# A vision tower on one core: the order of VectorE's steps in the attention slot and after the convolution's first groups

## What was changed

VectorE's program is reordered in two places; no instruction is added or removed. In the slot the values' low part is taken after the key's two products and ahead of both query products, where it stood between the two query products. The four steps that prepare constants (two casts, a sum and its doubling), with the wait for the constants' transfer, stood ahead of the first group's normalising product `scale1(0)`; they now follow `scale1(1)`, in the loop's turn for group 2. The slot that is written out by hand for the fourth head pair of group 0 keeps its order.

```diff
@@ VectorE, after the bias steps
-                dve.wait_ge(const_in, 32)
-                nc.vector.tensor_copy(headrows[:, :], const[:, C_HEADROWS:C_HEADROWS + 128]).then_inc(wprep, 1)
-                nc.vector.tensor_copy(heads_r[:, :], const[:, C_HEADS:C_HEADS + 128]).then_inc(wprep, 1)
-                nc.vector.tensor_reduce(b2_sum, vec[:, V_B2:V_B2 + EXPERTS], AX_X, ALU.add).then_inc(wprep, 1)
-                dve.wait_ge(wprep, 6)
-                nc.vector.tensor_scalar(b2_sum, b2_sum, 2.0, None, ALU.mult).then_inc(wprep, 1)
-
                 def scale1(g):
...
+                def late_constants():
+                    dve.wait_ge(const_in, 32)
+                    nc.vector.tensor_copy(headrows[:, :], const[:, C_HEADROWS:C_HEADROWS + 128]).then_inc(wprep, 1)
+                    nc.vector.tensor_copy(heads_r[:, :], const[:, C_HEADS:C_HEADS + 128]).then_inc(wprep, 1)
+                    nc.vector.tensor_reduce(b2_sum, vec[:, V_B2:V_B2 + EXPERTS], AX_X, ALU.add).then_inc(wprep, 1)
+                    dve.wait_ge(wprep, 6)
+                    nc.vector.tensor_scalar(b2_sum, b2_sum, 2.0, None, ALU.mult).then_inc(wprep, 1)
@@ slot(g, j, odd)
                         rope(g, j, K, COS)
-                        rope(g, j, Q, SIN)
                     if exists(g) and exists(v_item(g, j, odd)):
                         low_values(*v_item(g, j, odd))
                     if exists(g):
+                        rope(g, j, Q, SIN)
                         rope(g, j, Q, COS)
@@ for g in range(2, GROUPS)
                     scale1(g - 1)
+                    if g == 2:
+                        late_constants()
```

## What the kernel has to compute

```python
# convolution tokens
y = conv(concat(x, shifted x), conv_w) + conv_b               # 64 x 49 x 128
h = ((y - mean) * rsqrt(var + 1e-3) * gamma + beta) @ dense_w + dense_b
# attention on layernorm(h)
xn = rms_norm(x, gamma)
q, k, v = split(xn @ w_qkv)
q, k = rope(q), rope(k)            # x * cos + rot(x) * sin, rot swaps neighbours
h = h + softmax(q @ k.T * 64 ** -0.5) @ v @ w_out
# feed forward on layernorm(h): top_p are the two largest router probabilities, normalised
for i in range(2):
    hid = gelu((x * top_p[i]) @ W1[e] + b1[e])                # all 8 experts e
    out = out + sum over e of hid @ W2[e] + b2_sum
h = h + out
```

## Where the time went without the edit

| | before |
|---|---|
| median of 3 runs | 627.05 us (625.35 to 629.68) |
| the profiled execution: time, span | 635.62 us, 633.6 us |
| mean granted TensorE clock | 0.97 |
| TensorE matmul busy | 584.9 us (92%) |
| VectorE busy | 494.8 us (78%) |
| ScalarE busy | 434.1 us (69%) |
| GpSimd busy | 460.6 us (73%) |

### One profiled run, no edit

The page is one execution under the profiler, slowest core; times in us unless marked ns, Lnnn a source line. Parts: engine busy times, 40 slices in busy tenths (PEclk is TensorE's granted clock), DMA queues, the critical chain, the costliest instruction groups (busy, mean ns, idle before and its releaser), DMA issues.

```text
span 633.6 us, 16756 instructions
## 1 busy us (share of the span) xinstructions
PE 584.9 (92%) x5894; PEld 451.9 (71%) x5967; DVE 494.8 (78%) x776; ACT 434.1 (69%) x688; POOL 460.6 (73%) x443
## 2 busy tenths in 40 slices
PE   2779999899999999999888899999999999999997
PEld 1445657778787777776666687878878787887885
DVE  4214356677878778786589999999999999999995
ACT  0136547556656466565588888888888888887885
POOL 0036077787867667686065998989989898998996
PEclk9979999799989989898989999999999999999999
DMA  8968661111111112121210000000000000000000
GB/s 197 227 179 220 186 163 66 63 64 70 66 54 66 55 63 69 54 73 35 81 54 1 2 14 1 14 1 1 13 0 13 0 0 13 0 13 0 14 1 13
DMA packets 19833, 35.09 MB, mean 55 GB/s; under 512 B 3372, under 2 KB 13220, under 8 KB 19772
## 3 DMA queue, kind: packets, MB, share of 16 engines
q1 hardware_dynamic: 19052, 32.92, 17.8%
q10 hardware_dynamic: 720, 1.32, 0.8%
HBM read 19.78 MB, written 1.61 MB: 34 GB/s over the span
## 4 chain that ended last, share of the span: by engine, by line
PE 31%; issue 8%; DVE 6%; ACT 3%; POOL 2%; DMA 1%; POOLq 0%; DVEq 0%; ACTq 0%
PE psum L1205 12%; PE psum L1184 5%; PE psum L1186 5%; PE psum L1185 5%; DVE scaled L1270 4%; POOL hidden L1419 2%; PE psum L1198 2%; DVE hidden_lo L1286 2%; ACT act_out L1355 1%; PE psum L1200 1%; PE psum L1199 1%; DMA w_sb<-in_w 1%; ACT L1355 0%; DVE f_hi L1261 0%; DVE weight_diag L324 0%
## 5 line engine op out<-in xcount | busy, mean ns | idle before, releaser
L1419 POOL TENSOR_TENSOR hidden<-act_out 128x392 f32<-128x392 f32 x256 | 276.2, 1097 | 51.0 <-ACT act_out L1355 44.9
L1355 ACT ACTIVATE act_out<-scaled,vec 128x784 f32<-128x784 f32 x256 | 237.6, 946 | 46.2 <-DVE scaled L1270 22.4
L1270 DVE TENSOR_TENSOR scaled<-psum,scales 128x784 f32<-128x784 f32 x256 | 243.5, 969 | 13.8 <-PE psum L1186 8.3
L1205 PE MATMUL psum<-hidden,w_sb 128*128 128x392 f32 x384 | 157.9, 494 | 0.0
L1184 PE MATMUL psum<-f_hi,w_hi 128*128 (+1 forms) x256 | 144.6, 565 | 1.9 <-DVE f_lo L1263 1.3
L792 POOL TENSOR_TENSOR early<-early,swapped 128x392 f32<-128x392 f32 x64 | 68.8, 1076 | 41.1 <-DMA swapped<-early 40.3
L1186 PE MATMUL psum<-f_hi,w_lo 128*128 (+1 forms) x256 | 87.4, 341 | 0.0
L1185 PE MATMUL psum<-f_lo,w_hi 128*128 (+1 forms) x256 | 87.3, 341 | 0.0
L655 DVE TENSOR_TENSOR early<-psum,const 128x392 f32<-128x392 f32 x128 | 68.1, 558 | 20.5 <-PE psum L891 13.3
L1205 PEld LDWEIGHTS psum<-hidden,w_sb 128*128 128x128 f32 x384 | 70.9, 190 | 0.8
L1184 PEld LDWEIGHTS psum<-f_hi,w_hi 128*128 128x128 f32 x256 | 48.4, 189 | 30.2 <-DVE f_lo L1263 2.0
(11 more groups left out here) (163 smaller groups left out, 1203.8 us busy)
## 6 DMA issues: line engine op xcount, KB each, us to landing
swapped<-early SPq DMA_DIRECT2D x128, 98.0 KB, 2.0
patch<-in_patches SPq DMA_DIRECT2D x32, 367.5 KB, 4.8
scales<-in_w SPq DMA_DIRECT2D x8, 256.0 KB, 5.2
w_sb<-in_w SPq DMA_DIRECT2D x8, 256.0 KB, 4.4
early<-in_inner_w SPq DMA_DIRECT2D x3, 600.0 KB, 8.0
out<-result SPq DMA_DIRECT2D x8, 196.0 KB, 1.9
scales<-in_w_qkv ACTq DMA_DIRECT2D x1, 768.0 KB, 9.4
wo_sb<-in_w_out ACTq DMA_DIRECT2D x1, 256.0 KB, 8.8
```

What stands on the lines that cost most here:

```text
L1205: pe.matmul(to, w2_sb[:, c, :], hidden[:, c % HIDDEN, :], start=(c == 0), stop=False).then_inc(down_done, 1)
L1270: nc.vector.tensor_tensor(scaled[:, c % DEPTH, :].rearrange("p (i t) -> p i t", i=2), psum[:, c % DEPTH, 0:T].unsqueeze(1).broadcast_to([1 ...
L1355: nc.scalar.activation(act_out[:, c % DEPTH, :], scaled[:, c % DEPTH, :], ACT.Gelu, bias=vec[:, V_B1 + c:V_B1 + c + 1]).then_inc(gelu_done, 1)
L1419: nc.gpsimd.tensor_tensor(hidden[:, c % HIDDEN, :], act_out[:, c % DEPTH, 0:T], act_out[:, c % DEPTH, T:2 * T], ALU.add).then_inc(hidden_d ...
```

## A guess before measuring

The prediction took TensorE's idle stop in the convolution and its scores' waits for the values' low part in the attention slots as bounds: 627.05 - 6.9 - 3.3 = 616.9 us, between 611.5 and 621.5.

## On the chip

New time over old: 0.987, so faster.

| | before | after |
|---|---|---|
| median on the same chip | 628.37 us (4 runs) | 623.51 us (619.09 to 624.91, 4 runs) |
| ratio, after to before | | 0.987 (95% interval 0.982 to 0.992) |
| the profiled execution: time, span | 635.62 us, 633.6 us | 624.91 us, 622.9 us |
| mean granted TensorE clock | 0.97 | 0.982 |
| TensorE matmul busy | 584.9 us | 579.8 us (93%) |

The ratio is a gain of 1.3%, or 8.2 us of the 627.05 us that the prediction started from, where 10.2 us were forecast; 627.05 x 0.987 = 618.9 us, while the median of these runs, 623.51 us, lies 2 us above the range given.

A forecast was written before the change was run, and what follows sets the result against it.

The forecast's parts named there:

- The convolution's term: Convolution stage: TensorE's 6.0 us wait goes, up to 2.4 us of clock returns, less 1.5 us of new waits: -6.9 us.
- The slot's term: Attention slots: half of the 6.6 us that TensorE's scores wait for the values' low part goes, -3.3 us.
- The way to the other side: Attention slots: query's row swap ends GpSimd's wait in all 29, each 0.68 us longer: 639.9 us; slower by over 1%: 0.04.

## Afterwards

### Why the prediction was right in its direction and wrong in part of its sum

**The cause.** Most of the gain comes from four small constant steps that no longer stand, with their wait for a transfer, ahead of the first group's normalising product. The product's factor was ready at 26.09 us, the product started at 35.13, and TensorE stood idle for 6.00 us of that; after the change the product starts 0.03 us behind its factor and the idle time is gone. With the constants' move alone the kernel took 626.11 us beside 634.83 us (ratio 0.9854, interval 0.979 to 0.992), as much as with the whole change (0.987 and 0.9875 in two measurements). The times alone do not single it out, as a kernel with the wait left in and filled with matmuls on constants had a ratio of 0.9881 (0.9785 to 0.9977); the traces do, where 5.9 of the 8.2 us are won by the end of this part of the convolution. The ready product stood behind a cast that comes earlier in VectorE's program for 8.5 us (26.09 to 34.58). The Trainium skill says of VectorE's queue that it is strictly first in, first out (TensorE: Matmul & The Clock Gate, section "Architectural detail: the array is 16× 32×32, not 1× 128×128"), and the trace agrees.

**The convolution's term was right in mechanism and nearly in size.** The prediction added 6.0 us of wait and up to 2.4 us of clock, and took off 1.5 us for patches still in flight: -6.9 us. The end of this part of the convolution is marked by ScalarE's first high part of x. It started at 56.28, 53.97 and 55.27 us in three traces with the constants in the old place (mean 55.17), and at 49.20, 48.73, 48.03, 50.16 and 50.08 in five with them moved (mean 49.24): -5.9 us. The wait is gone in all of the latter. The clock's share was measured by filling the wait with matmuls on constants: the granted clock behind it was 1.00 instead of 0.53, and the same work took 4.92 us instead of 6.44 to 7.32, so 1.5 to 2.4 us. What is given back is, as an estimate from these, 6.0 + 1.5 to 2.4 - 5.9 = 1.6 to 2.5 us. In the trace after, TensorE waits 0.46 us for a square and 1.29 + 0.36 us for group 2's patches; waits for patches of 0.2 to 1.3 us stood in the traces with the old place too, so these waits account for 0.8 to 1.9 us of it.

**The slot's term was the step that failed.** The prediction took half of the 6.6 us that the scores waited for the low part, -3.3 us, and let GpSimd's waits for swapped rows stay, as they were mostly the key's. They were (20.3 of 21.1 us from 90 to 300 us, 18.6 after), but the query's waits, 0.8 us before, became 8.0 us, and the sum grew to 26.7 us. TensorE's waits did fall: for the low part, the query's high part and the maxima together they were 11.0 us in the second trace with the constants moved and the old order, and 8.1 and 6.4 us in two traces of the whole change. Yet no time came of it there: on top of the constants' move no gain of the new order is seen (0.987 and 0.9875 with it, 0.9854 and 0.9877 without it), while the new order alone is worth more than forecast, ratio 0.9911 (0.9875 to 0.9946) or 5.6 us. Neither is -3.3 us, and that the sum came out near is in part luck.

**What the low part's position does.** It sets time in the slots, and not by the waits alone: with the low part taken behind both query products, and the query's sine product where it was, the kernel was 6 us slower (ratio 1.0095, 1.0057 to 1.0133). The new order in the third slots of the groups alone gave 0.9955 (0.9916 to 0.9994), half of the gain from a quarter of the slots. Whether the clock is part of the price is not shown. In the trace before, a wait of 0.4 to 0.8 us for the low part in a group's third slot is mostly followed by a stretch of some 3.5 us at half clock in the next. But with the constants alone moved, waits of 0.94 and 0.81 us were not, and with the new order such stretches came without these waits: 21, 16 and 21.5 us of half clock in the attention in three traces, against 25, 38.5, 15 and 21 us in four with the old order.

**The way to the other side did not come.** It was a later swap of the query that costs 0.68 us in each of the 29 slots, 19.7 us. The query's waits for its swap did appear (8.0 us), but the whole change was faster. With the sine product a further product later than in the change, GpSimd waited longer for swapped rows (29.8 us), and the median of six executions was 629.08 us beside 634.83 us before the change: a loss near 20 us is excluded, one of about 3 us against the whole change (626.40 us) is not.

**What stays open** is whether the parts really do not add, and why: 0.9911 x 0.9854 = 0.977, and the whole gave 0.987 and 0.9875, but the ends of the parts' intervals multiply to 0.967 and 0.987, which overlaps the whole's 0.982 to 0.992. In the traces, the time from the second to the last high part of the values, which spans nearly the whole attention, was 212.4, 219.2, 208.7 and 216.5 us with the old order and 209.3, 208.3 and 209.4 with the new one; with a spread of 10 us among executions with the old order, single traces cannot settle it. Part of the spread goes with the clock. Among executions whose mean granted clock lay between 0.980 and 0.984 the averages are 630.1 us (seven, before the change), 626.2 (four, the constants' move alone), 627.5 (five, the slot's order alone) and 626.6 (four, the whole change measured again): gains of 3.9, 2.5 and 3.5 us. The rest of each gain came with a higher mean clock, and so few executions leave the sum open here too.

### What to carry to other kernels

An engine that works through its program in order, as VectorE does here, makes every instruction behind a wait pay for that wait, so a step that nobody needs soon, and that depends on a late transfer, belongs behind the work that is ready; look in the timeline for a long idle time that ends in a tiny instruction. A wait of TensorE costs more than its length where the granted clock is low behind it (here 1.5 to 2.4 us on top of 6.0), and part of a removed wait comes back as the next one: price the next transfer before you book the gain. Moving a step within a busy slot trades waits, and the sum of waits then predicts the time badly, so measure the part alone and together with the rest. Where executions of one kernel spread by 2% with their mean clock (here 627.45 to 640.31 us before the change, on one chip), compare those of equal clock before you credit a gain of 1% to the edit.

### What the runs showed of the hardware that was not expected

The same stop of 6 us was followed by different lengths of half clock in executions whose work behind it is the same: to about 40.7 us in the trace before and to about 37.5 us in that with the slot's order alone, with the dense product starting at 35.75 and 34.27 us. In the attention a wait of under 1 us in a stretch with small matmuls can precede 3.5 us at half clock (0.61 us ending at 229.38; 0.54 from 231.5 to 235.0 us), while the same slot after the change, with 0.33 us of wait, kept 1.00. With the constants alone moved, no half clock followed waits of 0.94 and 0.81 us (ending at 227.39 and 254.34 us). And one execution of the kernel with the low part last was granted 0.75 in most of its stretches from 22 us to the end and took 730.2 us, where the others took 637.67 to 647.77.
